# A perceiver layer: the order of cross-attention and the weighing product of self-attention

### What is the reference?

```python
# cross-attention: queries from layernorm(x), keys and values from the context
q = rmsnorm((x_n @ Wq).reshape(B, Sq, H, D), gq)
k = rmsnorm((ctx @ Wk).reshape(B, Skv, H, D), gk)
attn = softmax(einsum('bqhd,bkhd->bhqk', q, k) * scale)
x = x + einsum('bhqk,bkhd->bqhd', attn, ctx @ Wv).reshape(B, Sq, H * D) @ Wo
# self-attention on layernorm(x): 16 heads of 32, over the 32 rows of a batch
mixed = x_n @ Wqkv.T
attn = softmax(einsum('gqd,gkd->gqk', q, k) * norm)
x = x + reorder(einsum('gqk,gkd->gqd', attn, v)) @ Wproj.T + bproj
# then a mixture of 8 experts, two for each row
x = x + ffn(layernorm(x))
```

### What does the change do?

Cross-attention: all last rows are split once at the start, written to DRAM and loaded per batch onto 4 x 3 of 128 partitions; the last row's softmax weights go through one transpose in place of four, and ScalarE and VectorE put their parts into a block layout; seven key units stand between the spread and the transposes (four before), the scores of the next batch follow the transposes, ahead of the output product; squares stand between the exponentials; the second output copy moves into the next batch. Self-attention: the loop is unrolled, four tiles are weighed together once in two blocks, each matmul in another strip of 32 columns than the one before, GpSimd does VectorE's part of the placing, and the result is copied in quarters of 128 partitions.

```diff
@@ attend, TensorE
-                def one(i, k):
+                def scores(i, k):
                     pe.wait_ge(q_lo, 2 * i + k + 1)
                     for g in range(HG):
                         for c in range(CC):
                             done = three_products(
...
+                def one(i, k):
+                    b = 2 * i + k
+                    turn_factors(i, k)
                     if within(i, k + 1):
                         keys(i, k + 1, range(0, 1))
-                    pe.wait_ge(turned_lo, 2 * i + k + 2)
+                    if within(i, k - 1):
+                        pe.wait_ge(out_copied, CC * b)
+                    pe.wait_ge(turned_lo, b + 2)
                     for g in range(HG):
                         done = pe.matmul(ps_turn[g // 2][:, g % 2 * L:(g % 2 + 1) * L], spread[:, g, :],
                                          turned_parts[:, :], start=True, stop=True)
...
-                        keys(i, k + 1, range(1, 5))
+                        keys(i, k + 1, range(1, FIRST))      # FIRST = 8 = UNITS
...
-                    for g in range(HG):
-                        done = pe.transpose(ps_scores[0][0:LAST, g * P:(g + 1) * P],
-                                            probs[:, g, L:S].to_broadcast([P, LAST]), ident[:, :])
-                    done.then_inc(probs_turned, 1)
+                    pe.wait_ge(last_widened, b + 1)
                     if within(i, k + 1):
-                        keys(i, k + 1, range(5, UNITS))
+                        pe.wait_ge(keys_squared, unit(i, k + 1, (FIRST - 1) // 2 * 2 + 1))
+                    pe.transpose(ps_keys[0][:, 0:P], last_wide[:, :],
+                                 ident[:, :]).then_inc(last_prob_turned, 1)
+                    if within(i, k + 1):
+                        keys(i, k + 1, range(FIRST, UNITS))
+                        scores(i, k + 1)
...
-                        pe.matmul(ps_turn[c][:, :], row_parts[:, c * P:(c + 1) * P], prob_parts[:, :],
+                        if c == 0:
+                            pe.wait_ge(parts_made, HG * b + HG)
+                        pe.matmul(ps_turn[c][:, :], row_parts[k % 2][:, c * P:(c + 1) * P], prob_parts[:, :],
                                   start=False, stop=True).then_inc(out_ready, 1)
@@ attend, ScalarE
+                    if within(i, k - 1):
+                        out_copy(i, k - 1, 1)
                     squares(i, k + 1, range(0, 1))
...
                     for g in range(HG):
...
-                        if g == 1:
-                            squares(i, k + 1, range(2, 3))
-                    squares(i, k + 1, range(3, 5))
+                        if g != 1:
+                            squares(i, k + 1, range(2 + (g + 1) // 2, 3 + (g + 1) // 2))
+                    squares(i, k + 1, range(5, FIRST))
@@ attend, VectorE
+                def place_last(i, k):
+                    dve.wait_ge(last_prob_signed, 2 * i + k + 1)
+                    for g in range(HG):
+                        mine = slice(g * Q, (g + 1) * Q)
+                        dve.scalar_tensor_tensor(prob_parts[mine, g * P:(g + 1) * P],
+                                                 ps_keys[0][mine, 0:P], prob_sign[mine, 1:2],
+                                                 last_signed[mine, :].bitcast(F32), ALU.mult,
+                                                 ALU.add).then_inc(parts_made, 1)
@@ self_attend, TensorE
-                    for h in range(half * H // 2, (half + 1) * H // 2):
-                        done = pe.matmul(ps_o[quadrant((T * k + t) % 4), h // 4 % 2, h % 4 * P:(h % 4 + 1) * P],
-                                         v_sb[k % 2][:, t, h * D:(h + 1) * D], own[t][:, h, :],
-                                         start=True, stop=True)
+                    for h in range(4):
+                        head = 4 * quarter + h
+                        for i in range(TOGETHER):
+                            v = v_sb[(T * group + i // T) % 4]
+                            done = pe.matmul(ps_o[quarter % 2][quadrant(i), h * P:(h + 1) * P],
+                                             v[:, i % T, head * D:(head + 1) * D], own[i][:, head, :],
+                                             start=True, stop=True)
                     done.then_inc(out_ready, 1)
```

More of the change, by code:

```diff
@@ L517, in attend @@
     UNITS = ST * KN
-    LAST = 2 * Q + 1
+    SPARE = SP2
+    ROLES = 3
+    FIRST = 8
     wk_rows, wv_rows = [w.rearrange("(c p) (j n) -> j p c n", p=P, n=BANK) for w in (wk, wv)]
@@ L535, in attend @@
         rows_in = [mem.sbuf(f"rows_in{i}", [P, ST, C]) for i in range(2)]
-        row_in = [mem.sbuf(f"row_in{i}", [LAST, C]) for i in range(2)]
         rows_hl = mem.pair("rows", [P, ST, C])
-        row_parts = mem.sbuf("row_parts", [LAST, C], F32R)
+        row_parts = [mem.sbuf(f"row_parts{i}", [P, C], F32R) for i in range(2)]
+        last_rows_hl = mem.pair("last_rows", [B, C])
         q_in = [mem.sbuf(f"q_in{i}", [P, CC, H * Q]) for i in range(2)]
@@ L583, in attend @@
         rows_lo = mem.sem("rows_lo")
-        row_lo = mem.sem("row_lo")
+        last_rows_in = mem.sem("last_rows_in")
+        last_rows_hi = mem.sem("last_rows_hi")
+        last_rows_lo = mem.sem("last_rows_lo")
+        last_stored = mem.sem("last_stored")
+        row_parts_in = [mem.sem(f"row_parts_in{i}") for i in range(2)]
+        row_cleared = mem.sem("row_cleared")
         q_hi = mem.sem("q_hi")
@@ L591, in attend @@
         keys_root = mem.sem("keys_root")
+        roles_drawn = mem.sem("roles_drawn")
+        roles_half = mem.sem("roles_half")
+        roles_made = mem.sem("roles_made")
+        parts_cleared = mem.sem("parts_cleared")
+        turned = mem.sem("turned")
         spread_filled = mem.sem("spread_filled")
         spread_made = mem.sem("spread_made")
-        turned = mem.sem("turned")
         turned_hi = mem.sem("turned_hi")
@@ L652, in load_rows @@
                                  ctx_rows[b].rearrange("(t p) c -> p t c", p=P)).then_inc(rows_loaded[k % 2], 16)
-                    sp.dma_start(row_in[k % 2][0:LAST:Q, :],
-                                 ctx_last[b].to_broadcast([3, C])).then_inc(rows_loaded[k % 2], 16)
+                    for r in range(ROLES):
+                        sp.dma_start(row_parts[k % 2][r:P:Q, :].bitcast(F32),
+                                     last_parts[b, r:r + 1, :].to_broadcast([HG, C])).then_inc(row_parts_in[k % 2], 16)
                 def load_q(i, k):
@@ L675, in _ @@
                 load_q(0, 0)
-                sp.wait_ge(padded, 3)
-                load_rows(0, 0)
+                sp.dma_start(last_rows[:, :], ctx_last.rearrange("b a c -> b (a c)")).then_inc(last_rows_in, 16)
                 load_q(0, 1)
                 load_ctx_t(0, 2)
+                sp.wait_ge(last_rows_lo, 1)
+                for r in range(ROLES):
+                    sp.dma_start(last_parts[:, r, :], last_rows_hl[r % 2][:, :].bitcast(F32)).then_inc(last_stored, 16)
+                sp.wait_ge(row_cleared, 2)
+                sp.wait_ge(last_stored, 16 * ROLES)
+                load_rows(0, 0)
                 def one(i, k):
@@ L715, in last_keys, with turn_factors @@
                     done.then_inc(keys_ready, 1)
[L717 to L720, removed]
+                def turn_factors(i, k):
+                    b = 2 * i + k
+                    pe.wait_ge(keys_root, ST * b + ST + 1)
+                    for t in range(ST):
+                        done = pe.transpose(ps_scores[0:H, t, SPARE:SPARE + P], k_rstd[:, t, :], ident[:, :])
                     done.then_inc(turned, 1)
@@ L784, in _ @@
                 keys(0, 0, range(UNITS))
-                turn_factors(0, [last_rstd[:, :]])
+                pe.wait_ge(keys_root, 1)
+                pe.transpose(ps_scores[0:H, HG - 1, SPARE:SPARE + P], last_rstd[:, :],
+                             ident[:, :]).then_inc(turned, 1)
                 pe.wait_ge(spread_made, 1)
@@ L792, in _ @@
                 pe.wait_ge(last_kept, 1)
+                scores(0, 0)
                 by_pairs(pe, one, 1)
@@ L807, in squares, with out_copy @@
                             square(unit(i, k, u), u % 2, False)
[L809 to L812, removed]
-                def one(i, k):
-                    turned_high(2 * i + k + 1, L)
+                def out_copy(i, k, c):
+                    if c == 0 and within(i, k - 2):
+                        act.wait_ge(stored[k % 2], 16 * (i + k // 2))
+                    act.wait_ge(out_ready, CC * (2 * i + k) + c + 1)
+                    act.activation(out_sb[k % 2][:, c, :], ps_turn[c][:, :], ACT.Copy).then_inc(out_copied, 1)
+                def one(i, k):
+                    b = 2 * i + k
+                    act.wait_ge(turned, b + 2)
+                    act.activation(turned_parts[0:H, :].rearrange("h (t p) -> h t p", t=ST),
+                                   ps_scores[0:H, 0:ST, SPARE:SPARE + P], ACT.Copy).then_inc(turned_hi, 1)
```

(242 more changed lines are left out.)

272 lines of the change are left out of this document (131 added, 141 removed).

### What did one profiled run look like?

One profiled execution on the slowest core, in us unless ns is written; L12 is line 12 of the kernel. 1 busy time (PEld: TensorE's weight loads), 2 busy tenths in 40 slices (PEclk: granted clock), 3 DMA queues, 4 the chain that ended last, 5 costly groups with the idle time before them and its releaser, 6 DMA issues. The chain is left out here.

```text
span 2586.5 us, 43851 instructions
## 1 busy us (share of the span) xinstructions
PE 2435.8 (94%) x14003; PEld 2060.7 (80%) x14003; DVE 1599.5 (62%) x3764; ACT 1203.0 (47%) x2314; POOL 1077.3 (42%) x926
## 2 busy tenths in 40 slices
PE   7999969999999999999999999799998999768997
PEld 5888858888888888888888888688887888557896
DVE  6555546666666666666666666654445565575774
ACT  4333325555555555555555555543332444314664
POOL 3444435555555555555555555300000000023775
PEclk9999989999999999999999999899998999877998
DMA  4343342222222222222222222475541000453665
GB/s 154 115 122 117 110 148 70 77 73 73 84 86 73 73 73 92 79 73 73 82 89 73 73 73 91 124 200 146 137 107 49 1 1 1 159 187 66 114 115 82
DMA packets 211267, 241.74 MB, mean 93 GB/s; under 512 B 10560, under 2 KB 161280, under 8 KB 209920
## 3 DMA queue, kind: packets, MB, share of 16 engines
q1 hardware_dynamic: 200896, 216.73, 26.7%
q0 software_dynamic: 10304, 24.12, 5.4%
HBM read 152.74 MB, written 88.08 MB: 93 GB/s over the span
## 5 line engine op out<-in xcount | busy, mean ns | idle before, releaser
L801 ACT ACTIVATE a_k_sq<-a_ps_keys 128x512 f32<-128x512 f32 x516 | 306.2, 593 | 326.9 <-PE a_ps_keys L23 221.2
L21 PE MATMUL a_ps_keys<-a_wk_hi,a_ctx_t_hi 128*128 128x512 f32 x1024 | 422.6, 413 | 3.8 <-ACT a_k_sq L801 3.8
L23 PE MATMUL a_ps_keys<-a_wk_hi,a_ctx_t_lo 128*128 128x512 f32 x1024 | 405.0, 395 | 0.0
L22 PE MATMUL a_ps_keys<-a_wk_lo,a_ctx_t_hi 128*128 128x512 f32 x1024 | 404.2, 395 | 0.0
L868 DVE TENSOR_REDUCE a_k_ms<-a_k_sq 128x4 f32<-128x512 f32 x512 | 344.1, 682 | 80.2 <-ACT a_k_sq L801 61.0
L1002 POOL TENSOR_TENSOR a_k_rstd<-a_k_var,all_minus_half 128x16 f32<-128x16 f32 x128 | 372.7, 2912 | 14.5 <-PE a_ps_turn L720 4.1
L21 PEld LDWEIGHTS a_ps_keys<-a_wk_hi,a_ctx_t_hi 128*128 128x128 f32 x1024 | 192.9, 188 | 51.0 <-issue 4.1
L23 PEld LDWEIGHTS a_ps_keys<-a_wk_hi,a_ctx_t_lo 128*128 128x128 f32 x1024 | 192.9, 188 | 46.2
L22 PEld LDWEIGHTS a_ps_keys<-a_wk_lo,a_ctx_t_hi 128*128 128x128 f32 x1024 | 193.9, 189 | 37.0
L982 POOL TENSOR_TENSOR a_q_lo<-a_q_in,a_q_hi 128x1024 fp32r<-128x1024 f32 x64 | 160.7, 2511 | 117.5 <-DVE a_q_hi L906 117.5
L998 POOL TENSOR_TENSOR a_k_var<-a_k_ms,all_eps 128x16 f32<-128x16 f32 x128 | 27.5, 215 | 415.0 <-DVE a_k_ms L868 415.0
(11 more groups left out here) (301 smaller groups left out, 6838.4 us busy)
## 6 DMA issues: line engine op xcount, KB each, us to landing
scores_scratch<-q_staged SPq DMA_DIRECT2D x64, 512.0 KB, 4.1
a_q_in<-scores_scratch SPq DMA_DIRECT2D x64, 512.0 KB, 4.1
values_scratch<-kept_x_res SPq DMA_DIRECT2D x64, 512.0 KB, 2.9
ahead_u_in<-values_scratch SPq DMA_DIRECT2D x64, 512.0 KB, 5.2
a_ctx_t_in<-in_ctx_t SPq DMA_DIRECT2D x64, 258.0 KB, 4.2
a_rows_in<-in_ctx_rows SPq DMA_DIRECT2D x64, 256.0 KB
all_raw<-in_experts SPq DMA_DIRECT2D x8, 1473.5 KB, 7.0
q_x_in<-in_x SPq DMA_DIRECT2D x8, 512.0 KB, 5.6
```

Of the source, the lines that this page charges most:

```text
L21: pe.matmul(out, left_hi, right_hi, start=first, stop=False)
L22: pe.matmul(out, left_hi, right_lo, start=False, stop=False)
L23: return pe.matmul(out, left_lo, right_hi, start=False, stop=last)
L801: act.activation(k_sq[place][:, :], ps_keys[place][:, :], ACT.Square, scale=float(P) ** -0.5).then_inc(keys_squared, 1)
```

### How fast was the old version?

| | |
|---|---|
| median of 3 runs | 2587.54 us (2587.24 to 2588.82) |
| profiled execution | 2588.24 us, span 2586.5 us |
| TensorE busy | 2435.8 us (94%) |
| VectorE, ScalarE, GpSimd busy | 1599.5, 1203.0, 1077.3 us |
| first and last score matmul of cross-attention | 384.3 and 1653.8 us |
| mean granted TensorE clock | 0.969 of full speed |

### What did the forecast say?

TensorE was taken to bound cross-attention and self-attention. From 2587.5 us, 32 us (some 0.5 us x 64 batches) and 36 us came off, giving 2519.5; the forecast was 2521 us, range 2500 to 2548.

### Did it help?

Run time went down by 4.1%.

The kernel after takes 2482.8 us (2477.94 to 2483.98), 0.9589 of the time before, interval 0.9572 to 0.9605: 105 us faster, where 66 were forecast and 2500 was the lower end of the range. The profiled execution took 2483.98 us with a span of 2482.3 us.

A forecast was written before the change was run, and what follows sets the result against it.

The forecast's parts named there:

- One transpose for the last row in place of four saves 0.35 us a batch: Cross-attention: four transposes of the last row's weights take 0.47 us, 0.12 each; keeping one saves 0.35 us a batch.
- The eight transposes of the softmax weights wait some 0.35 us, and seven key units ahead of them end that: Cross-attention: these transposes take 1.31 us, 0.94 without waiting; three more key units delay them some 4 us, ending the wait.
- A new wait ahead of the spread product takes back 0.1 to 0.3 us: Cross-attention: the second output copy, now ahead of the spread product, may cost 0.1 to 0.3 us a batch.
- TensorE bounds both parts: Cross- and self-attention: TensorE runs end to end through a 20.03 us batch and is busy 194.7 of 200 us in self-attention.
- Rotating over four column strips costs about 19 us in place of 59.5, of which 36 us remain: Self-attention's weighing: 32 halves fall from 59.5 us to 19; 36 of the possible 40 us are counted as gain.
- The rival: Both parts: column strips don't overlap, spread product held up 1 us a batch; about 2620 us, chance of slower 0.03.

### Why was the prediction right about the sign and too small?

**The main cause.** Of 105 us, 66 come from cross-attention, where a batch fell from 20.08 to 19.03 us on TensorE: 0.38 us by the spread product on 128 rows in place of 48 (with 48 put back alone the kernel took 21.7 us more), 0.33 us by one transpose for the last row in place of four, 0.28 us by transposes of the softmax weights that no longer wait, and 0.06 us in the rest. Another 40 come from self-attention: its 32 weighing matmuls of two quarters, which go to four strips of 32 columns in turn, take 1.89 us; all in one strip they take 7.10 us, and the kernel 2523.9 us in place of 2482.8. (The value projection gives 2 us back.)

**"One transpose for the last row in place of four saves 0.35 us a batch": right.** 0.436 us became 0.110, 21 us in all.

**"The eight transposes of the softmax weights wait some 0.35 us, and seven key units ahead of them end that": right in kind, the size a little too large.** A key unit is the TensorE work of 128 x 512 keys of the next batch, 1.38 us. The transposes take 1.002 us where they took 1.282, so 0.28 us went; the prediction had put the rate without a wait at 0.94. Timeline of the kernel after, VectorE scaling the weights and TensorE's loads for the transposes:

```profile
1007.74 1.14 DVE L981 TENSOR_SCALAR a_probs<-a_probs,a_share 128x257 f32<-128x257 f32 x4
...
1011.38 1.03 PEld L790 LDWEIGHTS a_ps_turn<-all_ident,a_probs 128*128 128x128 f32 x8
```

The weights are complete at 1007.74 + 1.14 = 1008.88, 2.5 us before the first load. With only four units ahead of the transposes and all else as after, the kernel took 2557.6 us, 75 us more: the units take nothing off TensorE, they lie over the chain from the turned factors through exponentials to weights. That chain is longer in the new order (8.62 us where it was 8.01), so the 75 us are not a gain on the kernel before.

**"A new wait ahead of the spread product takes back 0.1 to 0.3 us": wrong, and the step that failed.** The spread product lays the key factors out over the rows of the scores, behind the first key unit, and the wait was to come from a copy on ScalarE (the second output copy) that the change puts in front of it. That copy ends in time, by 0.1 us in this batch:

```profile
1000.47 0.57 ACT L849 ACTIVATE kept_x_res<-a_ps_turn 128x512 f32<-128x512 f32 x1
...
1000.92 0.19 PEld L23 LDWEIGHTS a_ps_keys<-a_wk_hi,a_ctx_t_lo 128*128 128x128 f32 x1
1001.15 0.65 PEld L779 LDWEIGHTS a_ps_turn<-a_turned_parts,a_spread 128*128 128x128 f32 x4
```

The copy is done at 1001.04, and the spread product's load starts 0.23 us behind its neighbour, the usual distance. On the other side, a wait that the kernel before already had was not seen. Its spread product contracted over 48 rows; the weight load for it started 0.3 us late in every batch, and from this load to the next key unit it was 0.664 us in place of 0.586. The change widens the tiles to 128 rows, a line that the prediction never priced. The stretch gets 0.38 us shorter. With 48 rows put back alone, the kernel took 2504.5 us, 21.7 us more. The step was thus 0.38 us of gain where the forecast had a loss of about 0.2, and 64 x 0.58 = 37 us is nearly the whole distance between 2521 and 2482.8 us.

**"TensorE bounds both parts": wrong for one stretch of a batch of cross-attention before.** With the 128 rows put into the kernel before alone, it took 2587.9 us, as before. The spread product came 0.3 us sooner, and a square and the softmax weights held TensorE up by as much: 8.01 us from the turn of the factors to the transposes in both. TensorE counted as busy there in the profile, because modelled ends of matmuls cover waits of this size; the starts of the loads show them. So the wider rows pay only in the new order, where the key units ahead of the transposes cover that chain; then each 0.1 us a batch on TensorE is worth 6.4 us. That it is the seven units which make the difference follows from these times; no run has seven units in the old order.

**"Rotating over four column strips costs about 19 us in place of 59.5, of which 36 us remain": right, a little small.** At 1.89 us for two quarters the product holds TensorE for 8 x 1.89 = 15 us. 40.1 us remain of 59.5 - 15.1 = 44. The start of the phase grew, from the first transposes to the first score product, from 24.2 to 27.9 us. Behind the last projection TensorE waits 12.2 us in one piece for the placed weights, where the kernel before waited 8.6 us in five:

```profile
2103.18 5.99 PE L1483 MATMUL s_ps_o<-s_own,s_v_sb 128*32 128x128 f32 x128 [12.16 <-ACT s_own L1548]
```

These two make 7 us, so some 3 us came back elsewhere in the phase; where was not traced.

The Trainium skill, "TensorE: Matmul & The Clock Gate", Part 3, states that matmuls with few output columns run concurrently when each output goes to another strip, with 2.38 times the speed for three strips. The trace agrees in kind: four strips gave 7.10 / 1.89 = 3.8.

**The rival** (strips don't overlap, and the output copy holds the spread product up by 1 us a batch: 2620 us) fell on both counts: 1.89 us against 7.10 for the strips, and a copy that ends before the load. Its sum was also too high: 1 us a batch against the 0.70 us that were to be saved is 0.3 us, not 0.5, which gives about 2607 us.

### What carries over to other kernels?

Price every shape that a diff changes, also one that seems to be only tidying: here zero rows in a matmul were worth 22 us. Where a busy share of 100% comes from modelled ends, compare the starts of neighbouring weight loads with their usual distance; a load that comes late shows lost time. Before counting work taken off an engine, ask whether another chain runs across the same stretch: the same edit was worth nothing in the old order and 22 us in the new one.

### What was not expected of the hardware?

A first weight load of 48 rows started 0.56 us behind the load of 128 rows ahead of it; with 128 rows in the same place it started 0.23 us behind it. Both held in two orders of the program. A load of 65 rows (the last row's parts before) showed no delay, 0.23 us. From the first load of the spread product to the next key unit it took 0.664 us on 48 rows and 0.586 on 128, but not because the four loads of 48 rows were slow: they follow one another every 0.11 to 0.12 us, and the lost time stands at the end, where the next key load comes 0.32 us behind the last of them (0.12 with 128 rows). So the cost lies at the two edges, going into the 48-row product and out of it. The weighing matmuls of self-attention, whose loads fill 32 columns, come late in the same way, 0.54 us behind their neighbour in the kernel before, where 0.23 is usual there too:

```profile
2063.42 0.19 PEld L23 LDWEIGHTS s_ps_m<-s_w_hi,s_x_lo 128*128 128x128 f32 x1
2063.96 1.67 PEld L1430 LDWEIGHTS s_ps_o<-s_own,s_v_sb 128*32 128x32 f32 x16 [0.36 <-issue]
```

The mechanism was not isolated.

The Trainium skill, "TensorE: Matmul & The Clock Gate", Part 3, "What overlaps and what doesn't", states that a weight load overlaps a running matmul only when their row groups differ. The trace differs, and the measurement decides: loads on all 128 rows follow each other every 0.23 us, each starts together with a matmul on the same rows and ends after 0.19 us, and the next matmul starts 0.23 us behind that one.

Runs of four matmuls in the same column strip still took only 4.26 us for 32, where one strip alone took 7.10: matmuls of the next strip overlap the second half of a run.
